# One exponential over two PSUM banks for a pair of attention heads in a two-layer transformer kernel

### What does this kernel compute?

```python
xn = layernorm(x)
x = x + attn0(xn) + moe0(xn)       # 16 causal heads of 8, rope; 8 experts, 2 chosen per token
xn = layernorm(x)
x = x + attn1(xn) + ffn1(xn)       # 16 heads of 8, then "ca" and "mc", 4 heads of 32 each; gated FFN

# each attention, for head h:
s = q[h] @ k[h].T / sqrt(hd)       # 512 x 512 (causal in layer 0)
out[h] = softmax(s, axis=-1) @ v[h]
```

### What does the change do?

`exp_unit` waits until both banks of the unit are written and exponentiates both with one instruction, which then counts 2 in `exp`; the waits of `trans` on `exp` (`tile - 1`) stay as they are. Four entries of the slot table move: `up` of expert tile 12 from 34 to 33, three `warm0` entries by one slot later, the first `warm1` entry by two slots earlier. The row maxima stay two instructions.

```diff
-AT.update({("up", i): at for i, at in enumerate((9, 12, 13, 16, 17, 20, 22, 24, 25, 29, 30, 32, 34, 35, 38), 0)})
+AT.update({("up", i): at for i, at in enumerate((9, 12, 13, 16, 17, 20, 22, 24, 25, 29, 30, 32, 33, 35, 38), 0)})
...
-AT.update({("warm0", i): at for i, at in enumerate((34, 37, 43, 47, 48, 51, 58, 65, 66, 70), 0)})
-AT.update({("warm1", i): at for i, at in enumerate((178, 181, 186, 188, 192, 192, 194, 194, 197, 199), 0)})
+AT.update({("warm0", i): at for i, at in enumerate((34, 37, 44, 48, 49, 51, 58, 65, 66, 70), 0)})
+AT.update({("warm1", i): at for i, at in enumerate((176, 181, 186, 188, 192, 192, 194, 194, 197, 199), 0)})
...
-                    for s in range(2):
-                        act.wait_ge(sem("trans"), 2 * (8 * g.n + j) + s + 1)
-                        a.activation(keys(g, c)[:, 2 * pair + s, q0:T], psum[:, TRA + s, q0:T],
-                                     ACT.Exp, scale=SCALE[main(g)]).then_inc(sem("exp"), 1)
+                    act.wait_ge(sem("trans"), 2 * (8 * g.n + j) + 2)
+                    a.activation(keys(g, c)[:, 2 * pair:2 * pair + 2, q0:T], psum[:, TRA:TRA + 2, q0:T],
+                                 ACT.Exp, scale=SCALE[main(g)]).then_inc(sem("exp"), 2)
```

### What did one profiled run look like?

How to read it: one execution, slowest core, us unless ns; L and a number is a source line. 1 busy time by engine, 2 the same in 40 slices (tenths; PEclk the granted TensorE clock), 3 DMA queues, 4 the chain that set the end, 5 groups by cost and what they waited for, 6 DMA issues and landing times.

```text
span 1749.9 us, 33947 instructions
## 1 busy us (share of the span) xinstructions
PE 1539.8 (88%) x11449; PEld 655.0 (37%) x11449; DVE 1202.1 (69%) x3135; ACT 1055.2 (60%) x2322; POOL 817.4 (47%) x728
## 2 busy tenths in 40 slices
PE   2587799889999999999999999999899999889877
PEld 1353353235333543345333543345333533232222
DVE  6553578667885789667975788678976677477523
ACT  2273375667657766676656765677557765736542
POOL 4246355435644555454645455354654461513142
PEclk9998698999999999999999999999999999979877
DMA  5851471136211541236212631145203620201010
GB/s 210 259 152 50 128 195 33 46 93 181 79 42 61 154 118 55 67 93 180 63 34 75 166 103 48 63 117 157 69 29 96 185 80 7 61 13 37 0 37 6
DMA packets 138876, 159.35 MB, mean 91 GB/s; under 512 B 15744, under 2 KB 100304, under 8 KB 137808
## 3 DMA queue, kind: packets, MB, share of 16 engines
q1 hardware_dynamic: 134608, 148.79, 29.1%
q0 software_dynamic: 4096, 8.40, 1.6%
HBM read 115.96 MB, written 40.85 MB: 90 GB/s over the span
## 4 chain that ended last, share of the span: by engine, by line
PE 61%; DVE 11%; ACT 10%; issue 8%; POOL 6%; DMA 3%; SPq 2%; POOLq 0%; ACTq 0%; DVEq 0%
PE banks L450 58%; DVE negmax L862 6%; ACT probs L1202 3%; ACT hm L1271 3%; POOL psums L1423 2%; DMA qkc<-relm 1%; ACT L1202 1%; DVE h L1086 1%; PE banks L714 1%; POOL halves L1379 1%; PE banks L667 1%; SPq L1554 1%; POOL w L1442 1%; ACT h L1320 1%; DVE h L1081 0%
## 5 line engine op out<-in xcount | busy, mean ns | idle before, releaser
L1202 ACT ACTIVATE probs<-banks 128x512 f32<-128x512 f32 (+3 forms) x1216 | 582.5, 534 | 362.1 <-PE banks L450 340.2
L862 DVE TENSOR_REDUCE negmax<-banks 128x1 f16<-128x512 f32 x768 | 491.9, 685 | 157.5 <-PE banks L450 153.9
L858 DVE CUSTOM_DVE_ANT_0 scr<-banks,mask_row 128x384 bf16<-128x384 f32 (+3 forms) x512 | 230.2, 487 | 156.0 <-PE banks L450 146.0
L450 PE MATMUL banks<-kp,qs 32*128 32x512 f16 (+3 forms) x1024 | 239.6, 360 | 64.4 <-DMA kp<-relk 21.1
L450 PE MATMUL banks<-probs,vp 128*32 128x512 f32 (+3 forms) x2048 | 241.1, 544 | 0.2 <-POOL probs L1375 0.2
L450 PE MATMUL banks<-qs,kp 32*128 32x512 f16 (+3 forms) x1024 | 218.3, 352 | 23.3 <-ACT probs L1202 15.9
L1463 POOL TENSOR_TENSOR h_lo<-h,h_hi 128x512 f16<-128x512 f32 x96 | 114.5, 1211 | 211.8 <-ACT h_hi L1314 116.0
L1403 POOL TENSOR_TENSOR hl<-hm,hh 128x512 f16<-128x512 f32 x120 | 139.9, 1168 | 136.3 <-DVE hh L1028 136.3
L1423 POOL TENSOR_TENSOR psums<-psums,probs 128x1024 f32<-128x1024 f32 x64 | 149.2, 2356 | 113.1 <-PE banks L450 113.1
L1271 ACT ACTIVATE hm<-banks,wt 128x128 f32<-128x128 f32 x480 | 137.7, 374 | 72.2 <-PE banks L450 71.7
L450 PE MATMUL banks<-qkc 97*128 97x512 f16 (+1 forms) x512 | 169.6, 404 | 8.8 <-DVE negmax L862 3.0
(11 more groups left out here) (211 smaller groups left out, 2457.1 us busy)
## 6 DMA issues: line engine op xcount, KB each, us to landing
wt<-wexp SPq DMA_DIRECT2D x120, 258.0 KB, 3.0
wt<-wexp SPq DMA_DIRECT2D x120, 256.0 KB, 3.0
qkc<-relm SPq DMA_DIRECT2D x96, 128.0 KB, 3.2
qs<-relq SPq DMA_DIRECT2D x64, 128.0 KB, 2.5
kp<-relk SPq DMA_DIRECT2D x64, 128.0 KB, 2.6
relm<-halves SPq DMA_DIRECT2D x32, 256.0 KB, 2.1
xg<-xslots SPq DMA_DIRECT2D x24, 256.0 KB, 3.0
yslots<-yv SPq DMA_DIRECT2D x24, 256.0 KB, 3.5
```

The lines of the kernel that those rows point to most:

```text
L450: return nc.tensor.matmul(psum[rows_, bank, cols_], lhsT, rhs, start=start, stop=stop)
L858: v.tensor_tensor_reduce(scr[:, s, 0:kw], psum[:, SCO + s, 0:kw], mask_row[:, T - kw:T], -1.0, 3e38, ALU.add, ALU.min, negmax[:, g.n % 2, ...
L862: v.tensor_reduce(negmax[:, g.n % 2, NC * h + c:NC * h + c + 1], psum[:, SCO + s, 0:kw], AX.X, ALU.max, negate=True).then_inc(sem("max"), 1)
L1202: a.activation(keys(g, c)[:, 2 * pair + s, q0:T], psum[:, TRA + s, q0:T], ACT.Exp, scale=SCALE[main(g)]).then_inc(sem("exp"), 1)
```

### How fast was the old version?

| what | value |
|---|---|
| median of three runs | 1743.77 us |
| profiled execution: its time / its span | 1751.61 us / 1749.9 us |
| TensorE (PE) busy | 1539.8 us, 88% of the span |
| VectorE (DVE) busy | 1202.1 us, 69% |
| ScalarE (ACT) busy | 1055.2 us, 60% |
| GpSimd (POOL) busy | 817.4 us, 47% |
| granted TensorE clock, mean | 0.949 of full speed |

### What was predicted before the run?

The prediction took TensorE's matmuls, 61% of the chain of waits, to set the end. A gain of 10 us and a cost of 7 us summed to -3 us, about 1741 us, no clear change; range 1718 to 1768 us.

### Did it help?

Change in run time: +0.65%.

The change makes the kernel slower: the median rises from 1744.48 us to 1755.15 us over five runs each, a ratio of 1.0065 with a 95% interval of 1.0046 to 1.0084. The forecast was 1741 us and no clear change.

What follows compares the result with a forecast made beforehand.

Steps and rivals of the forecast that it cites:

- What TensorE is bound by, and how often it waits: Whole kernel: TensorE's matmuls are 61% of the chain of waits, ScalarE 10%; ScalarE waits 340.2 us for TensorE before the exponentials.
- The exponentials' share of the chain: ScalarE's exponentials: claimed to hold only 4% of the chain of waits, or about 70 us.
- TensorE's 181 waits for the exponentials at the weight loads: Bank release: 78.7 us of waits, nearly all said to be hidden behind running matmuls, TensorE itself idling 17.5 us.
- The size of ScalarE's saving: Exponentials on ScalarE: 640 fewer instructions save some 0.075 us a pair, 48 us of ScalarE in all.
- The gain of 10 us from that saving: Chain: the exponentials' share keeps about 7% of 48 us, 5 us, and sooner-starting ScalarE neighbours perhaps as much again.
- The cost of 5 to 8 us: TensorE's matmul pairs: first bank free about 0.42 us later, exponential waits for the second matmul; 5 to 8 us more.
- The strongest way to the other side: Slots with little else for TensorE: overlap ends, 181 waits each show 0.15 us more, 27 us, 1768 us; slower 0.27.
- The moved slots: Slot table: its moved entries were claimed to be worth little either way.

### Why was the prediction wrong?

**The main cause.** The two banks used to form a ring of two: while ScalarE exponentiated one bank, TensorE refilled the other. One instruction over both banks, started when both are written and giving both back when it ends, makes it a ring of one, in which matmuls and exponential take turns. The longer instruction is not needed for the loss: two exponentials as before, whose banks are only given back together, made the kernel slower by 0.93% (0.57 to 1.30%). Most of the loss lies in the mixing groups (heads of width 32, whose matmuls use 97 rows of the array), 128 of 640 units. With the one exponential in these units alone the kernel was slower by 0.79% (0.59 to 0.98%, about 14 us of 1744.55 us), and with it in the 512 units of the main heads (width 8, 32 rows) alone the ratio was 1.0008 (0.9996 to 1.0020). Part of that contrast goes with the granted clock: between runs of equal clock the mixing groups cost 5 to 9 us and the main heads 3 to 4 us, estimates from a few runs. In the last mixing group, where matmuls and exponential do take turns, a unit took 1.30 to 1.37 us before and 2.21 to 2.24 us after at a granted clock of 0.50, and 1.27 to 1.56 us before and 1.80 us after at 1.00.

**What TensorE is bound by, and how often it waits: half right.** It was read rightly that TensorE's matmuls set the end and that ScalarE mostly waits for them. The exponentials' share of the chain was read as 4%; 1% of it is the 16 table loads of the same line. TensorE's 181 waits for the exponentials at the weight loads were taken as one kind. They were not. The main heads' pair of matmuls uses different 32-row parts of the array and runs side by side, two in 0.39 us, so that a late common release can cost nothing (in one stretch 1.46 us from the exponentials' start to the value matmuls before, 1.40 us after). The mixing groups' pair uses 97 rows and runs one after the other, 0.60 us. The Trainium skill, page "TensorE: Matmul & The Clock Gate", section "Part 3: Packing small matmuls — row/col tiling", says that small matmuls placed in different 32×32 tiles of the array run concurrently; the trace agrees, 0.39 us for two where one has 395 ns.

**The size of ScalarE's saving: right in kind, a third too large.** 48 us were forecast and 36 us measured (1055.2 to 1019.1 us busy); the long instruction took 1,026 ns against an estimate of 1,015 ns. The Trainium skill, page "ScalarE: Activation LUTs", section "What ACT_TABLE_LOAD costs", gives 186 ns plus 0.833 ns an element for an instruction with immediate scale and bias, and an overlap of about 93 ns back to back. The trace agrees within 2%: by these figures 1,024 elements take 1,039 ns, an estimate, and took 1,026 ns; a pair before overlapped by 0.10 us.

**The gain of 10 us from that saving: wrong, a step that failed.** It was priced by the exponentials' share of the chain and as much again for their neighbours. With the one exponential in the main heads alone 31 us of ScalarE's busy time went (1055.2 to 1023.8 us), and the time did not fall (1.0008). Whether joining gains anything where the banks are tied anyway is not settled: with two exponentials whose banks were given back together the ratio was 1.0093, with one, in the old slots too, 1.0053, and their intervals overlap.

**The cost of 5 to 8 us: wrong, the term that decided the sign.** The cost of giving the first bank back later was put at that because the pair of matmuls "ends at nearly the same moment as before". That holds in the main heads' stretch just named (1.46 and 1.40 us), but not at the changeover behind a mixing group, where TensorE idled 0.94 and 0.50 us before the main heads' first two pairs instead of 0.35 us before the first alone. In the last mixing group the new period is the sum of exponential, two matmuls in a row and the handing over in both directions, 2.21 to 2.24 us instead of 1.30 to 1.37 us. A gain of 10 us and a cost of 7 us were to give -3 us; measured were 10.7 us more between the medians.

**The strongest way to the other side: the mechanism was named, with the wrong size and place.** It said that in slots with little else for TensorE matmul pair and exponential no longer overlap, and took 0.15 us at each of 181 waits, 27 us. This is what happens in the last mixing group, 2.1 us. In five groups of the middle batches 0.69 us a group come on top, 0.12 us of it inside the 7th group and the rest at the first two pairs of the main heads behind it, which start late. The measured 1755.15 us lies inside the range of 1718 to 1768 us.

**The moved slots: right.** They were called worth little either way; with the two exponentials kept and the four slots moved the ratio was 0.9981 (0.9961 to 1.0000).

Both halves of the tie cost alone: two exponentials that free the banks together gave 1.0093, two that start together 1.0108. Of the latter's loss about half remains between two runs at an equal clock of 0.949 (1760.70 against 1751.15 us). What stays open: of the 10.7 us between the medians the timelines place 7.0 us in the sixteen mixing groups and the changeovers behind them. The rest is about what the main heads cost at equal clock, but no timeline here shows where. Why the granted clock differed between these kernels, and which units pay in the two kernels with two exponentials, was not settled.

### What carries over to other kernels?

Before joining two instructions that each work on one of two buffers, look at the buffers: where the pair is a ring between two engines, the joined instruction ends the overlap, and the new period is the sum of both engines' parts. Price that for each kind of unit by itself, in the stretch where nothing else fills the time, and not from waits summed over the whole span. Idle time that a release brings is a loss only if the work behind it isn't done faster for it: add busy and idle of the waiting group. Before a ratio near 1 is read as no cost, compare runs of equal granted clock.

### What did the runs show of the hardware that was not expected?

Two 32-row matmuls that are freed at the same moment take the time of one: 0.39 us a pair against 0.87 us when their banks came free 0.48 us apart. So the busy time of the main heads' 512-column matmuls fell from 150.7 to 127.6 us with the same work.

A short wait can be followed by the lower clock. In one batch after the change TensorE idled 0.37 us before a pair of matmuls at 1224.46 us, and the granted clock, 1.00 until then, was 0.71 and 0.50 in the next stretches:

```profile
1222.00:1224.00 2.00, 1.85 (x10) 0.71 (x10) 1.64 (x3) 1.95 (x4) 0.85 (x2) 1.00 0.00 0
1224.00:1226.00 2.00, 1.63 (x12) 0.39 (x11) 1.29 (x2) 1.22 (x2) 0.20 (x1) 0.71 0.00 0
1226.00:1228.00 2.00, 2.00 (x21) 1.21 (x16) 0.28 (x1) 0.00 (x0) 0.44 (x1) 0.50 0.00 0
1228.00:1230.00 2.00, 1.59 (x13) 0.70 (x12) 1.47 (x3) 1.47 (x3) 0.00 (x0) 0.93 0.01 2
```

The columns are the stretch in us, its length, the busy time (and number) of PE, PEld, DVE, ACT and POOL, the granted clock, the DMA share and GB/s. The two levels are 2.4 and 1.2 GHz. The kernel before has such drops in other places, and between 300 and 1500 us they are about as many in both traces (9 and 10), so they don't explain the difference between the two. They do go with the spread of the runs of one kernel: with the lowest and highest of its times in one round, 1738.60 and 1751.15 us, the kernel before had a mean granted clock of 0.957 and 0.949.
